# Late weights' halves split in every second step instead of every step

## The chip, the cores and the metric

The kernel runs on one core of a Trainium2 chip. The metric is the device time of one launch in microseconds; lower is better. Engines are named as in the profile: PE (matrix unit, PEld its weight loads), DVE (VectorE), ACT (ScalarE), POOL (GpSimd) and SP (SyncE, which only issues DMAs here).

## The reference

A gated block on 64 sequences of 64 tokens with 128 features (4096 tokens). First an attention part, then a mixture of experts, each added to the input through a tanh gate:

```python
def _L0_xattn_ref(x, enc_output, ...):            # 16 heads of 64
    a = attention(x, x, tgt_mask, sa_wq, sa_wk, sa_wv, sa_wo, sa_bo)
    x = layernorm(x + a, ln1_g, ln1_b)
    a = attention(x, enc_output, src_mask, ca_wq, ca_wk, ca_wv, ca_wo, ca_bo)
    x = layernorm(x + a, ln2_g, ln2_b)
    h = jax.nn.gelu(x @ fc1_w + fc1_b, approximate=False)
    return layernorm(x + h @ fc2_w + fc2_b, ln3_g, ln3_b)

def _L0_ffn_ref(x, ...):                          # 8 experts, top 2, and a shared one
    scores, idx = jax.lax.top_k(jax.nn.sigmoid(x @ Wr.T + rb), 2)
    out = shared expert(x) + sum of scores * expert[idx](x)   # silu(x@Wg.T)*(x@Wu.T)@Wd.T
```

## The kernel before

The tokens form 32 tiles of 128. Each tile goes through self attention (slot "sa") and cross attention (slot "ca"). ORDER puts the 64 slots in a row: sa 0 to 7, then sa and ca in turn (even steps sa, odd steps ca), and the last eight ca alone. Each engine has its own program, written as a loop over the same steps t = -5 to 80, and in a step it works on several slots at different stages: step t holds the scores and the softmax of slot t, the projections q, k, v of slot t+1, the output projection of slot t-2, and, for cross slots, the later stages 5 to 13 (fc1, fc2, layer norms, routing in batches of four tiles, sending rows to the experts). Nothing reorders this at run time: each engine takes its instructions in the written order and waits on semaphores. After the steps come the experts' blocks and the sum.

Products of weights are made with weights in two fp16 halves: a high part (value times 64, rounded) and a low part (what is left). For the weights needed late there are ten jobs (nine expert gate/up matrices and fc1), each of 128x512 fp32. SP loads a job into one of two buffers of the tile `early` (`load_late`, L224 to L226). ACT makes the high part of half a job, 128x256 (`late_high`, L588 to L591, tile `late_hi`), DVE the low part (`late_low`, L740 to L745, tile `late_lo`), so there are 20 halves k. JOB_STEP is 9: before the change the high part of half k stands in step 9+k and its low part in step 10+k, so they run through steps 9 to 28 and 10 to 29, one of each in each step. A load waits until both low parts of the job that held its buffer are done, and stands in every second step from 11 to 25.

In ACT's step the high part comes last, after the copies of q, k and v out of PSUM; the next instruction is `out_high` (L626, tile `a_o_hi`), with which the next step begins. In DVE's step the low part also comes last; the next one is `out_low` (L787, tile `a_o_lo`), then the maximum of the scores (L770, tile `a_top`) and the shift of the scores (L773). Just ahead of it, in an odd step, DVE ends its softmax sums (L778, L783) and the layer norm of the feed-forward (`feed_residual`, L815 to L821, tile `f_z`). POOL, as soon as the reciprocals of the sums are there (L783), multiplies the probabilities by them in two instructions (`probabilities`, L1086, tile `a_prob`). PE turns `a_o_lo` into the output projection at L420, ahead of it the high part's at L416; the weighted sum of the values is L405, and `a_o_hi` waits for its end. In ACT's odd step the gelu (L636) and the first exponential (L641) each load a function table.

Every eighth step, from 25 on, DVE starts a routing batch: the logits at L850 in steps 25, 33, 41, 49; the top two in steps 26, 34, 42, 50; the places at L880 to L887 in steps 27, 35, 43, 51. In the text a step begins where its L770 starts.

Of the kernel before, what the change touches and what calls it, by code (L numbers as in the profile page):

```python
# [40 lines left out]
JOBS = EXP + 2  # L41
JOB_STEP = 9
# [20 lines left out]
def network(nc, net, a, out):  # L63
# [11 lines left out]
    with ExitStack() as ctx:  # L75
# [98 lines left out]
        STEPS = range(-LEAD, NS + 17)  # L174
        X_CHUNKS = ((0, 2), (2, 8), (8, 16), (16, 32))
        BLANK_STEP = {(1 + 2 * e if e < EXP else 8 + e): e for e in range(2 * EXP)}
        UNITS = {66: (0,), 67: (1,), 68: (2,), 69: (3,), 70: (4,), 71: (5, 6), 72: (7,), 73: (8,), 74: (9,), 75: (10,), 76: range(11, 2 * NG)}
        BY_TANH = 4
        halves = lambda k: (k // 2, slice(WCOLS // 2 * (k % 2), WCOLS // 2 * (k % 2) + WCOLS // 2))
# [32 lines left out]
        @block.sync  # L212
        def _(sp):
            x_view = a["x"].rearrange("(n p) d -> p n d", p=P)
            mask_view = a["mask"].rearrange("(n b) s -> n (b s)", b=2)
            y_view = yd[0:2 * TOK].rearrange("(j p n) d -> j p n d", j=2, n=SLOTS)
            out_view = out.rearrange("(n p) d -> p n d", p=P)

            def load_weight(p, w):
                src = a[f"{p}_wo"].rearrange("(c p) n -> p c n", p=P) if w == "wo" else a[f"{p}_{w}"].rearrange("d (c n) -> d c n", n=P)  # L220
                sp.dma_start(raw[w], src).then_inc(w_in[w], 16)

            def load_late(k):
                if k > 1:  # L224
                    sp.wait_ge(w2_lo, 2 * (k - 1))
                sp.dma_start(raw2[:, k % 2], a["late"][:, JOB_ORDER[k]]).then_inc(raw2_in[k % 2], 16)  # L226

            def blank_region(e):
                first, repeats = (e * CAP, CAP // BLK) if e < EXP else (EXP * CAP + (e - EXP) * BLK, 1)
                sp.wait_ge(blank_at, e + 1)  # L230
                for half in range(2):
                    sp.dma_start(net.rows[first:first + repeats * BLK].rearrange("(n s p) c -> s p n c", s=2, p=P)[half],
                                 blank[:, e % 2, half].unsqueeze(1).to_broadcast([P, repeats, ROW])).then_inc(blanks[e % 2], 16)

            def copy_m(c):
                sp.wait_ge(m_done, c + 1)
                sp.dma_start(pay[:, 1, c % PAY, 0:P], pay[:, 0, c % PAY, 0:P]).then_inc(m_copied[c // TQ % 3], 16)

            sp.dma_start(x_all[:, 0:2], x_view[:, 0:2]).then_inc(x_in[0], 16)
            load_weight("sa", "wq")  # L240
            sp.dma_start(x_all[:, 2:8], x_view[:, 2:8]).then_inc(x_in[1], 16)
            for half in range(2):
                sp.dma_start(mask_u8[64 * half:64 * half + SLOTS], mask_view).then_inc(mask_in, 16)
            load_weight("sa", "wk")
            load_weight("sa", "wv")
            for dst, src in net.const_loads():
                sp.dma_start(dst, src).then_inc(const_in, 16)
            load_weight("sa", "wo")
            for n, (first, last) in list(enumerate(X_CHUNKS))[2:]:
                sp.dma_start(x_all[:, first:last], x_view[:, first:last]).then_inc(x_in[n], 16)  # L250
            for w in MATRICES:
                sp.wait_ge(w_lo, 4)
                load_weight("ca", w)
            sp.dma_start(c_all[:].rearrange("p n t -> p (n t)"), a["ctxT"]).then_inc(c_in, 16)
            load_late(0)
            load_late(1)
            sp.dma_start(net.router_raw[:], a["router"]).then_inc(router_in, 16)
            sp.dma_start(net.fc2[:], a["fc2"]).then_inc(late_in, 16)
            sp.dma_start(net.wd[:], a["wd"]).then_inc(late_in, 16)
            for t in STEPS:  # L260
                if t in BLANK_STEP:
                    blank_region(BLANK_STEP[t])
                if t == 9:
                    sp.wait_ge(w_lo, 8)
                    for n in range(4):
                        sp.dma_start(r[:, 8 * n:8 * n + 8], x_view[:, 8 * n:8 * n + 8]).then_inc(x_again[n], 16)
                if (t - JOB_STEP) % 2 == 0 and 2 <= (t - JOB_STEP) // 2 + 1 < JOBS:
                    load_late((t - JOB_STEP) // 2 + 1)
                c = at_stage(t, 9)
                if c is not None:  # L270
                    copy_m(c)
            sp.wait_ge(table_done, 1)
            for n in range(2):
                sp.wait_ge(blanks[n], 32 * EXP)
            sp.wait_ge(w2_lo, 2 * JOBS)
            for n in range(3):
                sp.wait_ge(sent[n], 32 * TQ * len(range(n, NQ, 3)))
            for b in range(NB):
                if b >= XS:
                    sp.wait_ge(scattered[(b - XS) % YS], 32 * ((b - XS) // YS + 1))  # L280
                    sp.wait_ge(row_turned, b - XS + 1)
                row = sp.value_load(table[0:1, 1, b:b + 1], min_val=0, max_val=ROWS - BLK)
                sp.dma_start(xs[:, b % XS], net.rows[bass.ds(row, BLK), :].rearrange("(s p) c -> p s c", p=P)).then_inc(row_in[b % XS], 16)
            for n in range(YS):
                sp.wait_ge(scattered[n], 32 * len(range(n, NB, YS)))
            for g in range(NG):
                for j in range(2):
                    sp.dma_start(y_in[j][:, tiles(g)], y_view[j, :, tiles(g)]).then_inc(y_loaded[g], 16)
            for g in range(NG):
                sp.wait_ge(summed, g + 1)  # L290
                sp.dma_start(out_view[:, tiles(g)], r[:, tiles(g)]).then_inc(stored, 16)
            sp.wait_ge(stored, 16 * NG)
# [290 lines left out]
        def _(act):  # L583
# [4 lines left out]
            def late_high(k):  # L588
                n, cols = halves(k)
                act.wait_ge(raw2_in[n % 2], 16 * (n // 2 + 1))  # L590
                nc.scalar.activation(late_hi[:, JOB_ORDER[n], cols], raw2[:, n % 2, cols], ACT.Copy, scale=WSCALE).then_inc(w2_hi, 1)  # L591
# [84 lines left out]
            for t in STEPS:  # L676
                for p, w in order:
                    if split_at[p, w] == t:
                        split_high(p, w)
                if t == 4:  # L680
                    act.wait_ge(const_in, 16 * net.n_const)
                    nc.scalar.activation(net.gates[:], net.gates_raw[:], ACT.Tanh).then_inc(tanh_done, 1)
                if slot(t - 2):
                    out_high(t - 2)
                c = at_stage(t, 6)
                if c is not None:
                    gelu(c)
                if slot(t + 1):
                    copy_q(t + 1)
                if c is not None and slot(t):  # L690
                    load_exp_table()
                if slot(t):
                    exponential(t, 0)
                    exponential(t, 1)
                q = batch_at(t, 11)
                if q is not None:
                    router_exponential(q)
                if slot(t + 2):
                    tokens_high(t + 2)
                c = at_stage(t, 5)  # L700
                if c is not None:
                    x_high(c)
                if slot(t - 1):
                    copy_probs(t - 1)
                if slot(t + 1):
                    copy_k(t + 1)
                if slot(t + 1):
                    copy_v(t + 1)
                c = at_stage(t, 9)
                if c is not None:  # L710
                    m_high(c, t)
                if 0 <= t - JOB_STEP < 2 * JOBS:
                    late_high(t - JOB_STEP)
                if t == JOB_STEP + 2:
                    act.wait_ge(router_in, 16)
                    nc.scalar.activation(net.router_hi[:], net.router_raw[:], ACT.Copy, scale=WSCALE).then_inc(router_hi_done, 1)
                for u in UNITS.get(t, ()):
                    if u < BY_TANH:
                        gate_tanh(u)
                    else:  # L720
                        silu(u)
# [10 lines left out]
        def _(dve):  # L732
# [217 lines left out]
            for t in STEPS:  # L950
# [7 lines left out]
                n = first_layer_at(t + 5)  # L958
# [37 lines left out]
                c = at_stage(t, 6)  # L996
                if c is not None:
                    feed_residual(c, t)
                if 0 <= t - JOB_STEP - 1 < 2 * JOBS:
                    late_low(t - JOB_STEP - 1)  # L1000
                if t == JOB_STEP + 3:
                    dve.wait_ge(router_hi_done, 1)
                    nc.vector.scalar_tensor_tensor(out=net.router_lo[:], in0=net.router_raw[:], scalar=WSCALE, in1=net.router_hi[:],
# [284 lines left out]
```

## Time and profile before

| | |
|---|---|
| median of 3 runs (lowest, highest) | 874.52 us (872.37, 874.79) |
| profiled execution, its span | 872.26 us, 870.5 us |
| busy: PE, PEld, DVE, ACT, POOL | 776.4, 680.1, 626.7, 601.9, 540.7 us |
| mean granted TensorE clock | 0.968 of full speed |
| attention steps 0 to 63 begin | from 20.7 to 642.0 us of the span, 8.6 to 11.6 us each from step 9 on |

PE's busy time is 89% of the span, but a matmul that waits in PE's pipe also reads as busy, so the bound of a stretch is read from the chain of waits and from the idle time before single instructions, not from the shares.

### The profile page before, as it was taken

What the parts mean: (1) busy time and instruction counts of PE and PEld (TensorE: products, weight loads), DVE (VectorE), ACT (ScalarE), POOL (GpSimd) and SP (SyncE); (2) the same over time, 40 slices, a digit from 0 to 9 for tenths busy, and PEclk for the clock granted to TensorE, in tenths of its full rate; (3) what the DMA queues carried; (4) which work ended last, traced back from release to release, by engine and by line L of the source; (5) the groups of instructions that cost most, each with busy time, mean ns of one, the idle gap of its engine ahead of it and who ended that gap; (6) DMA issues with size and microseconds to landing.
All of it is one profiled execution on the core that took longest, in us unless ns stands there. A gap on an engine that the chain in (4) does not pass through costs nothing.

```text
span 870.5 us, 37255 instructions
## 1 busy us (share of the span) xinstructions
PE 776.4 (89%) x15938; PEld 680.1 (78%) x15938; DVE 626.7 (72%) x1478; ACT 601.9 (69%) x1000; POOL 540.7 (62%) x958
## 2 busy tenths in 40 slices
PE   4889999999999999999999999999985776999950
PEld 3778888888888888899889898898874544899950
DVE  3767778788888977988897887778776555344424
ACT  3667777888888788878888887887884331466630
POOL 2446466666655687678758766766676463377770
PEclk9999999999999999999999999999999798899995
DMA  7594486611100000000000000000000011334328
GB/s 204 215 290 103 102 205 155 164 50 34 31 25 18 13 18 12 7 13 25 6 9 19 18 7 12 18 13 7 12 19 16 19 50 32 86 106 111 108 68 292
DMA packets 75924, 59.05 MB, mean 68 GB/s; under 512 B 6161, under 2 KB 68497, under 8 KB 75505
## 3 DMA queue, kind: packets, MB, share of 16 engines
q1 hardware_dynamic: 71216, 47.21, 19.9%
q0 software_dynamic: 4544, 9.45, 3.2%
q8 instruction: 129, 2.11, 1.0%
q14 instruction: 35, 0.28, 0.1%
HBM read 24.62 MB, written 29.92 MB: 63 GB/s over the span
## 4 chain that ended last, share of the span: by engine, by line
PE 62%; DVE 14%; ACT 13%; issue 5%; POOL 3%; DMA 2%; SPq 0%; POOLq 0%; DVEq 0%
PE ps L33 11%; PE ps L34 10%; PE ps L35 10%; PE ps L405 6%; PE ps L382 5%; PE ps L393 5%; PE ps L416 4%; POOL y_rows L1167 3%; PE ps L420 3%; PE ps L521 3%; PE ps L442 3%; DVE a_o_lo L787 2%; ACT f_h L636 2%; ACT L636 2%; ACT a_prob L617 2%
## 5 line engine op out<-in xcount | busy, mean ns | idle before, releaser
L1086 POOL TENSOR_TENSOR a_prob<-a_prob,a_rtotal 128x512 f32<-128x512 f32 x128 | 134.2, 1069 | 86.2 <-DVE a_rtotal L783 85.7
L787 DVE TENSOR_TENSOR a_o_lo<-ps,a_o_hi 128x1024 f16<-128x1024 f32 x64 | 78.1, 1220 | 51.1 <-ACT a_o_hi L626 51.0
L607 ACT ACTIVATE a_qT<-ps 128x1024 f32<-128x1024 f32 x64 | 65.9, 1029 | 61.4 <-PE ps L35 61.2
L617 ACT ACTIVATE a_prob<-a_prob 128x512 f32<-128x512 f32 x128 | 75.7, 623 | 39.8 <-DVE a_prob L773 39.8
L1167 POOL DMA_INDIRECT y_rows<-a_pT,a_early x78 | 74.7, 957 | 42.6 <-issue 22.3
L773 DVE TENSOR_TENSOR a_prob<-ps,a_top 128x512 f32<-128x512 f32 x128 | 82.5, 686 | 2.2
L382 PEld LDWEIGHTS ps<-a_kT,a_qT 64*64 64x64 f32 x4096 | 73.7, 135 | 12.3 <-issue 8.1
L770 DVE TENSOR_REDUCE a_top<-ps 128x16 f32<-128x1024 f32 x64 | 77.7, 1214 | 7.1 <-PE ps L382 7.1
L382 PE MATMUL ps<-a_kT,a_qT 64*64 64x64 f32 x4096 | 74.1, 219 | 7.0 <-issue 7.0
L1161 POOL DMA_INDIRECT rows<-f_pay,f_at_i x64 | 64.9, 1015 | 21.3 <-issue 15.8
L626 ACT ACTIVATE a_o_hi<-ps 128x1024 f16<-128x1024 f32 x64 | 65.7, 1026 | 17.1 <-PE ps L405 16.7
L778 DVE TENSOR_REDUCE a_total<-a_prob 128x16 f32<-128x1024 f32 x64 | 76.9, 1202 | 0.0
L405 PEld LDWEIGHTS ps<-a_pT,a_v 64*64 64x64 f32 x4096 | 65.6, 135 | 11.3 <-issue 4.2
L405 PE MATMUL ps<-a_pT,a_v 64*64 64x64 f32 x4096 | 74.4, 221 | 0.0
L612 ACT ACTIVATE a_kT<-ps 128x1024 f32<-128x1024 f32 x64 | 65.8, 1028 | 5.9 <-PE ps L35 5.9
L602 ACT ACTIVATE a_v<-ps 128x1024 f32<-128x1024 f32 x64 | 66.1, 1033 | 3.7 <-PE ps L35 3.6
L1048 POOL TENSOR_SCALAR a_in_var<-a_in_mv 128x1 f32<-128x1 f32 x32 | 7.1, 223 | 98.3 <-DVE a_in_mv L753 98.3
L393 PE MATMUL ps<-ident,a_prob 128*128 128x128 f32 x512 | 67.2, 275 | 0.0
L621 ACT ACTIVATE a_pT<-ps 128x1024 f32<-128x1024 f32 x64 | 65.2, 1019 | 2.4 <-PE ps L393 2.0
L931 DVE TENSOR_TENSOR a_prob<-a_qT,ps 128x512 f32<-128x512 f32 x51 | 35.1, 688 | 43.8 <-ACT a_qT L660 43.8
L660 ACT ACTIVATE a_qT<-ps 128x512 f32<-128x512 f32 x51 | 30.5, 597 | 44.6 <-PE ps L35 44.6
L393 PEld LDWEIGHTS ps<-ident,a_prob 128*128 128x128 f32 x512 | 58.8, 143 | 0.1
(220 smaller groups left out, 2812.2 us busy)
## 6 DMA issues: line engine op xcount, KB each, us to landing
rows<-a_early SPq DMA_DIRECT2D x16, 1056.0 KB, 10.3
a_early<-rows SPq DMA_DIRECT2D x39, 132.0 KB, 2.9
a_early<-in_late SPq DMA_DIRECT2D x10, 256.0 KB, 6.0
c_all<-in_ctxT SPq DMA_DIRECT2D x1, 2048.0 KB, 12.7
x_gated<-in_x SPq DMA_DIRECT2D x4, 512.0 KB, 7.7
f_pay<-f_pay SPq DMA_DIRECT2D x32, 64.0 KB, 1.8
x_all<-y_rows SPq DMA_DIRECT2D x8, 256.0 KB, 5.4
c_all<-y_rows SPq DMA_DIRECT2D x8, 256.0 KB, 5.9
```

Of the source, the lines that this page charges most:

```text
L33: nc.tensor.matmul(out, w_hi, x_hi, start=start, stop=False, skip_group_check=True)
L34: nc.tensor.matmul(out, w_hi, x_lo, start=False, stop=False, skip_group_check=True)
L35: return nc.tensor.matmul(out, w_lo, x_hi, start=False, stop=stop, skip_group_check=True)
L382: ins = nc.tensor.matmul(out[cols, r, i, b], qT[rows, 2 * i + c, keys], kT[rows, 2 * i + c, keys], start=False, stop=True, skip_group_chec ...
L393: ins = nc.tensor.transpose(out[:, r, i], prob[:, n % 2, r, i].rearrange("p b s -> p (b s)"), ident[:])
L405: ins = nc.tensor.matmul(out[64 * r:64 * r + 64, b, c8], v[rows, n % 3, 2 * c8 + r], pT[rows, r, i, c], start=True, stop=True, skip_group_ ...
L617: nc.scalar.activation(prob[:, n % 2, r], prob[:, n % 2, r], ACT.Exp, scale=SCALE).then_inc(exp_done, 1)
L770: nc.vector.tensor_reduce(top[:].rearrange("p r g -> p (r g)"), src.rearrange("p r g s -> p (r g) s"), AX.X, ALU.max).then_inc(top_done, 1)
L773: nc.vector.tensor_tensor(prob[:, n % 2, r].rearrange("p i b s -> p (i b) s"), src[:, r], top[:, r].unsqueeze(2).to_broadcast([P, 8, S]), ...
L787: nc.vector.tensor_tensor(o_lo[:].rearrange("p c b s -> p b c s"), pair[2].rearrange("p b (c s) -> p b c s", c=8), o_hi[:].rearrange("p c ...
L1086: nc.gpsimd.tensor_tensor(p, p, rtotal[:, r].unsqueeze(2).to_broadcast([P, 8, S]), ALU.mult).then_inc(prob_done, 1)
L1167: nc.gpsimd.indirect_dma_start(out=yd, out_offset=bass.IndirectOffsetOnAxis(ap=xs[:, b % XS, s, P:P + 1].bitcast(U32), axis=0), in_=ys[:, ...
```

## The change

Three tables of steps take the place of the three conditions. The high part of halves 0 and 1 stays in steps 9 and 10, half k from 2 on goes to step 9+2k, so 13, 15, and so on to 47. The low part of halves 0 and 1 stays in steps 10 and 11, from 2 on it stands two steps after its high part: 15, 17, up to 49. From half 2 on all of them are in odd steps. The loads of jobs 2 to 9 move from steps 11, 13, ..., 25 to 13, 17, ..., 41.

```diff
+        HIGH_STEP = {(JOB_STEP + k if k < 2 else JOB_STEP + 2 * k): k for k in range(2 * JOBS)}
+        LOW_STEP = {t + (1 if k < 2 else 2): k for t, k in HIGH_STEP.items()}
+        LOAD_STEP = {JOB_STEP + 4 * n - 4: n for n in range(2, JOBS)}
...
-                if (t - JOB_STEP) % 2 == 0 and 2 <= (t - JOB_STEP) // 2 + 1 < JOBS:
-                    load_late((t - JOB_STEP) // 2 + 1)
+                if t in LOAD_STEP:
+                    load_late(LOAD_STEP[t])
...
-                if 0 <= t - JOB_STEP < 2 * JOBS:
-                    late_high(t - JOB_STEP)
+                if t in HIGH_STEP:
+                    late_high(HIGH_STEP[t])
...
-                if 0 <= t - JOB_STEP - 1 < 2 * JOBS:
-                    late_low(t - JOB_STEP - 1)
+                if t in LOW_STEP:
+                    late_low(LOW_STEP[t])
```

PE's and POOL's programs are the same in both kernels; ACT and DVE have as many instructions as before. The diff adds three lines, so the changed kernel's line numbers are higher by three there.

DVE at the end of an even step with a low part (step 20), before:

```order
L778 TENSOR_REDUCE a_total<-a_prob 128x16
L783 RECIPROCAL a_rtotal<-a_total 128x16
L803 TENSOR_SCALAR x_all<-x_all,a_mv,a_rstd 128x128
L846 TENSOR_TENSOR x_all<-ps,x_all 128x128
L744 SCALAR_TENSOR_TENSOR late_lo<-a_early,late_hi 128x256
L787 TENSOR_TENSOR a_o_lo<-ps,a_o_hi 128x2x8x64
L770 TENSOR_REDUCE a_top<-ps 128x16
```

and in the changed kernel:

```order
L781 TENSOR_REDUCE a_total<-a_prob 128x16
L786 RECIPROCAL a_rtotal<-a_total 128x16
L806 TENSOR_SCALAR x_all<-x_all,a_mv,a_rstd 128x128
L849 TENSOR_TENSOR x_all<-ps,x_all 128x128
L790 TENSOR_TENSOR a_o_lo<-ps,a_o_hi 128x2x8x64
L773 TENSOR_REDUCE a_top<-ps 128x16
```

The low part is gone from it, as from each even step from 12 to 28 (and from step 13).

DVE at the end of an odd step without a low part (step 31), before:

```order
L783 RECIPROCAL a_rtotal<-a_total 128x16
L803 TENSOR_SCALAR x_all<-x_all,a_mv,a_rstd 128x128
L815 TENSOR_TENSOR f_z<-ps,c_all 128x128
L817 BN_STATS f_st3<-f_z 128x6
L819 BN_AGGR f_mv3<-f_st3 128x2
L821 SCALAR_TENSOR_TENSOR f_z<-f_z,f_mv3,gate_gain 128x128
L787 TENSOR_TENSOR a_o_lo<-ps,a_o_hi 128x2x8x64
L770 TENSOR_REDUCE a_top<-ps 128x16
```

and in the changed kernel:

```order
L786 RECIPROCAL a_rtotal<-a_total 128x16
L806 TENSOR_SCALAR x_all<-x_all,a_mv,a_rstd 128x128
L818 TENSOR_TENSOR f_z<-ps,c_all 128x128
L820 BN_STATS f_st3<-f_z 128x6
L822 BN_AGGR f_mv3<-f_st3 128x2
L824 SCALAR_TENSOR_TENSOR f_z<-f_z,f_mv3,gate_gain 128x128
L747 SCALAR_TENSOR_TENSOR late_lo<-a_early,late_hi 128x256
L790 TENSOR_TENSOR a_o_lo<-ps,a_o_hi 128x2x8x64
L773 TENSOR_REDUCE a_top<-ps 128x16
```

The low part now stands between the feed-forward's norm and `a_o_lo`, and likewise in each odd step from 31 to 49.

## Rows read from the trace of the kernel before

**Rows 1.** The page's chain that ended last, share of the span by engine.

```profile
PE 62%; DVE 14%; ACT 13%; issue 5%; POOL 3%; DMA 2%; SPq 0%; POOLq 0%; DVEq 0%
```

**Rows 2.** Windows, steps 19-20, 39-40, 47-48, 25-28, 33-36, 41-44: stretch, length, busy by engine.

```profile
199.79:219.68 19.89, 19.60 (x467) 17.27 (x465) 17.04 (x39) 16.71 (x28) 13.11 (x27) 1.00 0.12 33
400.44:419.68 19.24, 18.67 (x451) 16.63 (x448) 15.36 (x36) 16.23 (x26) 16.89 (x30) 1.00 0.07 20
479.32:499.02 19.70, 19.70 (x472) 17.68 (x470) 15.74 (x36) 16.41 (x26) 15.72 (x28) 1.00 0.06 20
260.30:301.74 41.44, 38.74 (x916) 33.84 (x914) 37.50 (x100) 33.70 (x56) 26.22 (x51) 1.00 0.04 13
341.25:381.20 39.95, 39.21 (x935) 34.81 (x932) 34.82 (x96) 32.61 (x52) 25.91 (x51) 1.00 0.02 7
419.68:460.08 40.40, 40.09 (x950) 35.61 (x948) 35.11 (x95) 32.81 (x52) 25.47 (x50) 1.00 0.03 7
```

**Rows 3.** Chain of waits at the end of step 19: start, us, what.

```profile
208.59 1.18 DVE late_lo L744
```

**Rows 4.** Timeline of DVE, then of POOL, end of step 19: start, us, instruction.

```profile
208.51 1.27 DVE L744 SCALAR_TENSOR_TENSOR late_lo<-a_early,late_hi 128x256 f16<-128x256 f32 x1
...
207.36 2.13 POOL L1086 TENSOR_TENSOR a_prob<-a_prob,a_rtotal 128x512 f32<-128x512 f32 x2
```

**Rows 5.** Timeline of DVE, then of POOL, step 10; in brackets idle before.

```profile
119.70 0.42 DVE L744 SCALAR_TENSOR_TENSOR late_lo<-a_early,late_hi 128x256 f16<-128x256 f32 x1
...
119.70 2.33 POOL L1086 TENSOR_TENSOR a_prob<-a_prob,a_rtotal 128x512 f32<-128x512 f32 x2 [3.47 <-DVE a_rtotal L783]
```

**Rows 6.** PE's timeline: L420 after step 19, and after step 39.

```profile
210.96 0.62 PE L420 MATMUL ps<-a_hi_sa_wo,a_o_lo 128*128 128x128 f16 x8 [0.25 <-DVE a_o_lo L787]
...
411.20 0.61 PE L420 MATMUL ps<-a_hi_sa_wo,a_o_lo 128*128 128x128 f16 x8
```

**Rows 7.** Timeline of DVE, then of POOL, end of step 39.

```profile
408.89 0.35 DVE L821 SCALAR_TENSOR_TENSOR f_z<-f_z,f_mv,gate_gain 128x128 f32<-128x128 f32 x1
409.16 1.22 DVE L787 TENSOR_TENSOR a_o_lo<-ps,a_o_hi 128x1024 f16<-128x1024 f32 x1
...
408.02 2.13 POOL L1086 TENSOR_TENSOR a_prob<-a_prob,a_rtotal 128x512 f32<-128x512 f32 x2
```

**Rows 8.** DVE's timeline, end of step 20.

```profile
217.51 0.58 DVE L744 SCALAR_TENSOR_TENSOR late_lo<-a_early,late_hi 128x256 f16<-128x256 f32 x1
218.54 1.23 DVE L787 TENSOR_TENSOR a_o_lo<-ps,a_o_hi 128x1024 f16<-128x1024 f32 x1 [0.44 <-ACT a_o_hi L626]
```

**Rows 9.** Timeline of ACT, then of PE, end of step 20.

```profile
217.11 0.46 ACT L591 ACTIVATE late_hi<-a_early 128x256 f16<-128x256 f32 x1
217.48 1.02 ACT L626 ACTIVATE a_o_hi<-ps 128x1024 f16<-128x1024 f32 x1
...
216.25 1.16 PE L405 MATMUL ps<-a_pT,a_v 64*64 64x64 f32 x64
```

**Rows 10.** Chain of waits through steps 26 and 27: their low parts.

```profile
279.93 1.03 DVE late_lo L744
...
290.65 1.18 DVE late_lo L744
```

**Rows 11.** DVE's timeline, end of step 25.

```profile
268.85 1.22 DVE L821 SCALAR_TENSOR_TENSOR f_z<-f_z,f_mv,gate_gain 128x128 f32<-128x128 f32 x1
269.99 0.41 DVE L744 SCALAR_TENSOR_TENSOR late_lo<-a_early,late_hi 128x256 f16<-128x256 f32 x1
270.33 1.21 DVE L787 TENSOR_TENSOR a_o_lo<-ps,a_o_hi 128x1024 f16<-128x1024 f32 x1
```

**Rows 12.** Timeline of DVE, then of POOL, end of step 35.

```profile
370.94 0.35 DVE L821 SCALAR_TENSOR_TENSOR f_z<-f_z,f_mv,gate_gain 128x128 f32<-128x128 f32 x1
...
369.11 2.04 POOL L1086 TENSOR_TENSOR a_prob<-a_prob,a_rtotal 128x512 f32<-128x512 f32 x2
```

**Rows 13.** The page's DMA issues: KB each, us to landing.

```profile
a_early<-in_late SPq DMA_DIRECT2D x10, 256.0 KB, 6.0
```

## The prediction

> **What bounds the kernel now.** First the page's chain that ended last: PE carries 62% of it, DVE 14% and ACT 13% [rows 1]. An average over stages says little about the steps that change, so the next view is a table of windows, two steps at a time. From step 29 on the splits are over (only the last low part is left, in step 29). There an odd step and the even one behind it take 19.24 us; four such pairs outside the routing batches (31-32, 37-38, 39-40, 45-46) agree within 0.01 us, and one of them stands in [rows 2]. Through them the chain of waits runs on PE alone. With a high and a low part in each step a pair, 19-20, takes 19.89 us [rows 2], 0.65 us more, and there the chain leaves PE: it runs from ACT's gelu over its tables to DVE's sums and norms, and has the low part of the odd step in it with 1.18 us [rows 3].
>
> Why it costs 1.18 us is read in the timelines. In step 10 a low part that starts together with POOL's first product takes 0.42 us [rows 5]; in step 19 it takes 1.27 us, for it starts at 208.51, while POOL's two products run from 207.36 to 209.49 [rows 4]: the second one is under way, and the low part ends 0.29 us behind it. So it is held until the product that runs has ended. The even step's low part is also partly held (0.58 us), yet DVE still idles 0.44 us after it until ACT's a_o_hi is there [rows 8]. So in the pair it is the odd step's low part that the others wait for: PE's L420 waits 0.25 us for a_o_lo behind it, and after step 39, without a low part, it does not wait [rows 6].
>
> **The change, part by part**, counted against the profiled execution (872.26 us, of which 870.5 us are the span).
>
> (a) *Even steps 12 to 24 lose both parts: 0 us.* The low part had DVE's 0.44 us of idle time behind it, as said. The high part in step 20 ran to 217.57; a_o_hi began at 217.48, as the engine overlaps neighbours by some 0.1 us, but PE's L405, for which a_o_hi waits, ended only at 217.41 [rows 9]. Without the high part ACT could begin 0.07 us sooner at most. Were PE not late next, a_o_hi could begin where the high part began, 217.48 - 217.11 = 0.37 us sooner, in each of the four steps 18 to 24: bound -1.5 us. Steps 11 to 16 lie on PE in the chain of waits; nothing comes back there.
>
> (b) *Steps 25 to 28, the first routing batch, lose the parts of 26 and 28: -0.8 us.* Here DVE is the bound: the chain has step 26's low part with 1.03 us [rows 10]. What is late next is ACT, whose exponential in step 27 follows its table load and not DVE, so not all of it comes back. The four steps take 41.44 us; the two later batches, with no parts, take 39.95 and 40.40 us [rows 2]. To 39.95 I add what still stands in steps 25 and 27. In step 25 the feed-forward's norm, not the low part, is held by POOL (1.22 us instead of 0.35), and the low part adds 270.33 - 269.99 = 0.34 us [rows 11]. In step 27 the same 0.34, by (e). That gives 40.63, so -0.8 us. Bounds: -0.4 us on the base of 40.40 (41.08 us), -1.5 us if the two parts hid.
>
> (c) *Steps 31, 37, 39 and 45 gain a high and a low part: +2.6 us.* The high part, 0.46 us in [rows 9], comes ahead of a_o_hi on ACT; its cover is that a_o_hi in an odd step's end is needed only by DVE's a_o_lo, which is late behind the low part. The low part meets POOL as in step 19: in step 39 the place where it will start is 409.16, 1.14 us behind the start of POOL's products (408.02 to 410.15) [rows 7]; in step 19 it was 208.51 - 207.36 = 1.15 us [rows 4]. So I take the full 1.18 us. PE has room for part of it: a_o_lo ended at 409.16 + 1.22 = 410.38 and L420 began at 411.20 [rows 6, 7], 0.82 us later. The rest, and the shift of the scores behind it, makes the pair one of 19.89 us instead of 19.24: +0.65 us, four times. Bounds: 0 if the low part is not held (0.34 us, inside PE's 0.82), +1.18 us each if nothing absorbs.
>
> (d) *Step 47: +0.3 us.* Its pair already takes 19.70 us [rows 2], so up to 19.89 it is +0.2, and at most +0.65.
>
> (e) *The odd steps of the later batches: +1.7 us.* In 33, 41 and 49 the logits come as in step 25, so 0.34 us each, together +1.0 (bound 0, where PE is late anyhow). In 35 and 43 the norm before the place of the low part runs from 370.94 to 371.29, and POOL's products ended at 369.11 + 2.04 = 371.15 [rows 12]: nothing holds the low part there, so 0.34 us each, +0.7. The other end is step 27 before, 1.18 us [rows 10], so +2.4 for both; I take the nearer row, since step 27 was shifted by step 26's low part, which goes.
>
> (f) *Loads on SP: 0 us.* They land in 6.0 us [rows 13], and the high part follows four steps, some 40 us, after the load's step. A load waits for a low part of its own step; behind it on SP stand the blank rows and copies of finished tiles, which POOL reads steps later. If that cover went, ACT's high part would wait, and the whole step with it.
>
> Sum: 0 - 0.8 + 2.6 + 0.3 + 1.7 + 0 = +3.8 us, or 876.1 us for the profiled execution. The profiled execution lies 2.26 us below the median of the three runs, at their low end; against the median of 874.52 us it is 878.3 us. The forecast's own range: the bounds that are likely to meet give +1.5 (more back in (a) and (b)) to +6.2 us (held low parts in (e), +0.65 in (d)).
>
> **Rivals.** *The low part is not held in the new steps.* It would need to start ahead of POOL's second product, which begins near 409.1 in step 39, or behind it. Then (c) and (d) fall to 0 inside PE's 0.82 us, and -0.8 + 1.7 = +0.9 us are left: 875.4 us, no change. For it: the margin is only about 0.1 us, and lows of 0.41 us occur in [rows 11]. Against: the reciprocal on DVE releases both POOL's product and the path to the low part, so the distance (1.14 and 1.15 us) is fixed by the same instructions. The Trainium skill, "SBUF — State Buffer", section "Who interferes with whom", says that a VectorE instruction with two SBUF inputs and a GpSimd one that reads SBUF exclude each other for a whole instruction, and that the order of issue decides who blocks. By that rule a low part which began first would cost POOL, not DVE, and the sum would be this rival's; [rows 5] look like that case.
>
> *The even step's parts are what fills the pair (faster).* Place: steps 17 to 28. Price: if two parts of each kind per pair are too much but one of each fits the room of the pair, then each of the four pairs from 17 to 24 falls from 19.89 to 19.24, -2.6 us, the batch falls from 41.44 to the mean of the free ones, 40.18, -1.26 us, and the new steps cost nothing: -3.9 us, 870.6 us. It decides as soon as the odd low part's hold stays under PE's 0.82 us. Against it speak DVE's idle time behind the even low part [rows 8] and the 1.18 us in the chain [rows 3].
>
> *Held in the batches too (slower still).* If steps 27, 35 and 43 hold the low part for 1.18 us as step 27 did, (b) is 0 and (e) is 1.0 + 2.4: +6.3 us, 880.8 us.
>
> **How the numbers follow.** A difference of 0.3%, 2.6 us, is about what a measurement of this kernel can tell from no change. Chances: forecast 0.58, not held 0.27, faster 0.07, held in the batches 0.08. In the forecast's own spread some 0.08 of its 0.58 lie below +2.6 us. Slower: 0.50 + 0.08 = 0.58; same: 0.27 + 0.08 = 0.35; faster 0.07. The predicted time is 878.3 us. The range goes from 873.5 (the low end of the runs, 872.37, with some +1.1, which holds the not held case) to 881.0 us (the highest run, 874.79, with +6.2), and leaves out the faster case and the tails.
>
> **What would show it.** Right: low parts of about 1.27 us in steps 31, 37, 39, 45 and 47, pairs of 19.9 us there, L420 waiting for a_o_lo; 17 to 24 as long as before; steps 25 to 28 near 40.6 us. Wrong: low parts near 0.42 us there with pairs of 19.24 (not held), pairs in 17 to 24 shorter by over 0.3 us (the even parts mattered), or step 35 with a low part over 1 us.

## The result and the profile after

| | before | after |
|---|---|---|
| median of 17 runs (lowest, highest) | 874.54 us (867.87, 876.31) | 877.51 us (873.15, 880.51) |
| profiled execution, its span | 872.26 us, 870.5 us | 876.87 us, 875.1 us |
| mean granted TensorE clock | 0.968 | 0.971 |

The ratio of the times is 1.0038, with a 95% interval of 1.0023 to 1.0054: the changed kernel is slower, by some 3.3 us (2.0 to 4.7). The interval does not reach 1.

The page's chain that ended last, share of the span by engine, answers to [rows 1]:

```profile
PE 57%; ACT 16%; DVE 15%; issue 5%; POOL 3%; DMA 2%; SPq 0%; POOLq 0%; DVEq 0%
```

PE's share fell from 62% to 57%, ACT's rose from 13% to 16%: more of the program is paced by the chain through ACT and DVE. Where that is, the windows of the changed kernel tell (stretch, length, busy us of PE, PEld, DVE, ACT and POOL with instruction counts, granted clock, DMA share, GB/s). The lines are steps 19-20, 25-28, 31-32, 33-36, 39-40, 41-44, 47-48, and 17 to 24 as a whole; [rows 2] has the same steps before, but for 31-32 and 17-24.

```profile
200.85:220.75 19.90, 19.61 (x467) 17.29 (x465) 16.55 (x38) 16.52 (x27) 12.94 (x27) 1.00 0.07 20
261.10:302.17 41.07, 38.54 (x916) 33.81 (x914) 35.55 (x98) 33.56 (x56) 26.42 (x51) 1.00 0.05 13
322.46:342.35 19.89, 19.61 (x467) 17.29 (x465) 16.52 (x37) 16.51 (x27) 16.16 (x30) 1.00 0.07 20
342.35:384.16 41.81, 39.57 (x935) 34.81 (x933) 36.36 (x98) 33.36 (x54) 26.02 (x51) 1.00 0.05 13
404.05:424.06 20.01, 18.85 (x447) 16.38 (x445) 16.60 (x37) 16.63 (x27) 16.17 (x30) 1.00 0.06 20
424.06:465.06 41.00, 40.23 (x953) 35.76 (x952) 35.59 (x96) 33.23 (x54) 25.55 (x50) 1.00 0.05 13
484.94:505.28 20.34, 19.42 (x467) 17.35 (x465) 16.52 (x37) 16.52 (x27) 15.39 (x28) 1.00 0.06 19
180.64:261.10 80.46, 78.72 (x1866) 69.94 (x1864) 66.12 (x146) 66.34 (x105) 51.77 (x108) 1.00 0.09 25
```

These two, 31-32 and 17 to 24, before:

```profile
322.02:341.25 19.23, 19.23 (x467) 17.34 (x464) 15.35 (x36) 16.22 (x26) 16.22 (x30) 1.00 0.07 21
179.71:260.30 80.59, 78.60 (x1863) 69.64 (x1860) 68.53 (x150) 67.25 (x109) 52.34 (x108) 1.00 0.11 32
```

Three things are to be seen. Steps 19-20 have lost the even step's two parts and take 19.90 us, as before (19.89). Steps 17 to 24 take 80.46 us; before they took 80.59. And 31-32, which took 19.23 us before, as long as the free pair in [rows 2], now takes 19.89: one high and one low part in the odd step are enough for the whole of the slow pair. Which of the two does it, the first run below tells.

The low parts by their source line, with shortest, median and longest duration in ns:

```profile
L747 DVE SCALAR_TENSOR_TENSOR late_lo<-a_early,late_hi x20: 410/842/1268, 119.8 to 515.0; 128x256 f16<-128x256 f32 x20
```

Ten of the 20 take 1265 to 1268 ns, those of steps 17, 19, 21, 23, 29, 31, 37, 39, 45 and 47. The other ten, among them all seven in odd steps of routing batches (25, 27, 33, 35, 41, 43, 49), take 410 to 420 ns. Step 31 close up, in the timelines of DVE, POOL and PE (start, us, instruction, idle before in brackets):

```profile
330.92 0.35 DVE L824 SCALAR_TENSOR_TENSOR f_z<-f_z,f_mv,gate_gain 128x128 f32<-128x128 f32 x1
331.18 1.27 DVE L747 SCALAR_TENSOR_TENSOR late_lo<-a_early,late_hi 128x256 f16<-128x256 f32 x1
332.37 1.21 DVE L790 TENSOR_TENSOR a_o_lo<-ps,a_o_hi 128x1024 f16<-128x1024 f32 x1
...
330.04 2.12 POOL L1089 TENSOR_TENSOR a_prob<-a_prob,a_rtotal 128x512 f32<-128x512 f32 x2
...
333.64 0.62 PE L423 MATMUL ps<-a_hi_sa_wo,a_o_lo 128*128 128x128 f16 x8 [0.26 <-DVE a_o_lo L790]
```

It is [rows 4] over again: the low part starts 1.14 us behind the start of POOL's two products, ends 0.29 us behind their end (330.04 + 2.12 = 332.16, and 331.18 + 1.27 = 332.45), and PE waits 0.26 us for `a_o_lo`, where after step 39 before it did not wait [rows 6].

From step to step, the trace of after against that of before gives this account:

| steps | difference, us |
|---|---|
| 9 to 16 | +0.8 |
| 17 to 24 | -0.1 |
| 25 to 28 | -0.4 |
| pairs 31-32, 37-38, 39-40, 45-46 | +0.65, +0.65, +0.77, +0.64 |
| pair 47-48 | +0.64 |
| 33, 41, 49 | +0.33, +0.35, +0.34 |
| 35, 43 | +1.51, +0.26 |
| others up to 63 | +0.1 |
| behind the start of step 63 | -1.9 |
| together | +4.6 |

So the attention steps lost 6.5 us in this pair of executions, and 1.9 us of it came back at the end, in code that the change does not touch. Windows from step 63 to the end and of a part of it, before:

```profile
642.00:870.50 228.50, 165.16 (x1471) 140.57 (x1470) 115.42 (x307) 96.10 (x234) 127.40 (x169) 0.88 0.29 85
667.00:705.00 38.00, 25.74 (x156) 17.75 (x155) 24.32 (x104) 13.08 (x30) 17.84 (x35) 0.78 0.07 22
```

and after:

```profile
648.53:875.10 226.57, 162.53 (x1471) 138.72 (x1470) 115.29 (x307) 96.32 (x234) 127.46 (x169) 0.90 0.29 86
667.30:705.30 38.00, 22.46 (x173) 16.55 (x174) 26.11 (x110) 15.32 (x36) 18.56 (x39) 0.91 0.06 19
```

PE has the same 1471 matmuls behind step 63 in both, but in the 38 us shown the granted clock is 0.78 in one and 0.91 in the other. Both means lie between the two levels, 2.4 GHz (1.00) and 1.2 GHz (0.50), so the clock changes between them there. The profiled executions of the six experiments below, whose instructions behind step 63 are the same, spread from 227.6 to 230.7 us there. A difference of 1.9 us is within such a spread, so it is put down to these two executions and not to the change; the runs, +3.3 us, are the better measure of the whole, the steps the better measure of the parts.

### The profile page after: what moved, and what is told of

The parts are those of the page before. It is cut to its first block, busy times and chain, and to the rows that moved or that the text cites. A ratio compares the mean times of both kernels' runs of the same rounds, so it can differ in the third digit from the quotient of the medians.

```text
span 875.1 us, 37255 instructions
## 1 busy us (share of the span) xinstructions
PE 775.5 (89%) x15938; PEld 677.8 (77%) x15938; DVE 627.5 (72%) x1478; ACT 602.9 (69%) x1000; POOL 539.2 (62%) x958
## 4 chain that ended last, share of the span: by engine, by line
PE 57%; ACT 16%; DVE 15%; issue 5%; POOL 3%; DMA 2%; SPq 0%; POOLq 0%; DVEq 0%
PE ps L33 10%; PE ps L34 9%; PE ps L35 9%; PE ps L408 6%; PE ps L396 4%; PE ps L385 4%; PE ps L419 3%; PE ps L524 3%; POOL y_rows L1170 3%; ACT L639 2%; ACT L644 2%; PE ps L423 2%; ACT f_h L639 2%; ACT a_prob L620 2%; DVE a_o_lo L790 2%
## 5 line engine op out<-in xcount | busy, mean ns | idle before, releaser
L1089 POOL TENSOR_TENSOR a_prob<-a_prob,a_rtotal 128x512 f32<-128x512 f32 x128 | 132.3, 1055 | 88.8 <-DVE a_rtotal L786 88.2
```

What stands on the lines that cost most here:

```text
L1089: nc.gpsimd.tensor_tensor(p, p, rtotal[:, r].unsqueeze(2).to_broadcast([P, 8, S]), ALU.mult).then_inc(prob_done, 1)
```

## The experiments

The theory to test: what costs is the **place** of the low part, between the norm and `a_o_lo` in an odd step, because POOL's second product is under way there and holds it. Its rivals: that a pair with both an even and an odd part simply has **too much work** in it, that the high part on **ACT** costs the time, or that the hold is DVE's own **length of work** behind the norm. Each run is set against the kernel before on the same chip.

**Moving the low part forward in the same odd step.** In the changed kernel, from the end of DVE's step to the place behind the residual's norm, ahead of the products:

```diff
                 if slot(t - 2):
                     residual(t - 2)
+                if t in LOW_STEP:
+                    late_low(LOW_STEP[t])
                 if slot(t + 2):
                     tokens_low(t + 2)
...
                     feed_residual(c, t)
-                if t in LOW_STEP:
-                    late_low(LOW_STEP[t])
```

> The changed kernel with the low part moved inside DVE's step: from behind the feed-forward's norm to right behind the residual, ahead of tokens_low, where DVE idles some 1.25 us in an odd step for ACT's xc_hi, and POOL runs short instructions, not its products. Theory (the low part costs because POOL's second product holds it on DVE's path): pairs 17 to 24 and 31-32, 37-40, 45-48 take 19.24 us like pairs without parts, steps 25 to 28 about 40.2; against the kernel before 4 x -0.65 - 1.2 = -3.8 us, ratio about 0.9957, and some 7 us under the changed kernel. Rival (what costs is that odd steps are ACT's long ones with gelu and tables, so any extra high or low part there lengthens the pair): pairs stay at 19.9 us, ratio 1.003 to 1.004 as the changed kernel.

Measured: 872.13 us against 875.07, ratio 0.9963 (0.9945 to 0.9981). Its low parts by source line:

```profile
L747 DVE SCALAR_TENSOR_TENSOR late_lo<-a_early,late_hi x20: 391/393/394, 119.3 to 502.1; 128x256 f16<-128x256 f32 x20
```

its windows for 17 to 24 and 31-32:

```profile
181.91:259.64 77.73, 77.40 (x1857) 69.53 (x1855) 63.00 (x146) 66.20 (x105) 51.22 (x108) 1.00 0.10 26
319.84:339.08 19.24, 19.24 (x467) 17.34 (x465) 15.98 (x38) 16.50 (x27) 16.12 (x30) 1.00 0.07 21
```

and DVE's timeline of step 31 at the new place:

```profile
323.45 0.39 DVE L747 SCALAR_TENSOR_TENSOR late_lo<-a_early,late_hi 128x256 f16<-128x256 f32 x1
324.78 0.29 DVE L768 TENSOR_TENSOR a_xc_lo<-ps,a_xc_hi 128x128 f16<-128x128 f32 x1 [0.94 <-ACT a_xc_hi L601]
```

All 20 low parts are short, DVE still idles 0.94 us behind one for ACT, and the pairs fall to the free pair's 19.24 us. Nothing else moved, the high parts on ACT included, so the place of the low part makes the whole of the 0.65 us, and ACT is cleared. Steps 17 to 24 fall by 80.46 - 77.73 = 2.7 us, so the same price was in the kernel before, too.

**Low parts in even steps, high parts left in odd ones.**

```diff
-        LOW_STEP = {t + (1 if k < 2 else 2): k for t, k in HIGH_STEP.items()}
+        LOW_STEP = {t + 1: k for t, k in HIGH_STEP.items()}
```

> The changed kernel with each low part one step behind its high part instead of two, so from half 2 on in even steps 14 to 48; loads and high parts as in the changed kernel. Theory: in even steps DVE idles 1.4 us before a_o_lo, so even a held low part (0.6 to 1.3 us) is hidden; pairs 19.24 us, except the batches' even steps 18+8n (26, 34, 42), where DVE is the bound and the low part adds up to 1.0 us each. Against the kernel before -2.6 -0.6 +1.2 = about -2 us, ratio 0.998. Rival (odd steps are long through the high part on ACT): pairs stay near 19.9 us, ratio 1.003 to 1.004.

Measured: 871.11 us against 875.07, ratio 0.9960 (0.9942 to 0.9978). Windows of 31-32 and of 25-28:

```profile
317.47:336.70 19.23, 19.23 (x466) 17.34 (x464) 15.99 (x37) 16.51 (x27) 16.45 (x30) 1.00 0.12 33
257.40:297.32 39.92, 38.58 (x918) 33.96 (x916) 35.99 (x97) 33.29 (x54) 25.98 (x51) 1.00 0.05 12
```

and DVE's timeline, end of step 32:

```profile
334.20 0.42 DVE L747 SCALAR_TENSOR_TENSOR late_lo<-a_early,late_hi 128x256 f16<-128x256 f32 x1
335.56 1.23 DVE L790 TENSOR_TENSOR a_o_lo<-ps,a_o_hi 128x1024 f16<-128x1024 f32 x1 [0.94 <-ACT a_o_hi L629]
```

The even step has 0.94 us of idle time on DVE behind its low part, and the pair is free. In a batch an even step with a low part does lengthen: 26, 34 and 42 take 10.55 us, where after, without it, 26 takes 9.51. But the odd step behind gives it back in two of the three: 27 and 43 take 9.69 and 9.70 instead of 10.8 to 11.1, and only 35 keeps 10.61. This return was not in my expectation of 0.998, which the run undercut.

**How much of it is the work?** The low part with 8 columns instead of 256, in the changed kernel's own places; the other columns' low halves are cleared once and left out of the products:

```diff
-                nc.vector.scalar_tensor_tensor(out=late_lo[:, j, cols], in0=raw2[:, n % 2, cols], scalar=WSCALE, in1=late_hi[:, j, cols],
+                few = slice(cols.start, cols.start + 8)
+                nc.vector.scalar_tensor_tensor(out=late_lo[:, j, few], in0=raw2[:, n % 2, few], scalar=WSCALE, in1=late_hi[:, j, few],
...
+                if t == 0:
+                    nc.vector.memset(late_lo, 0.0)
```

> The changed kernel with a low part of 8 of the 256 columns of each half, in the same places (the rest of late_lo is cleared once, in step 0, where DVE idles; so the low halves of the late weights are left out but for those columns). Theory (hold): the small instruction still waits for POOL's second product, so it ends only some 0.2 to 0.25 us sooner; pairs about 19.65 us in place of 19.89, and against the kernel before +1 to +2 us, ratio 1.001 to 1.0025. Rival (the work of 256 columns is what costs): 0.06 us on the path, pairs 19.24 us, ratio about 0.996.

Measured: 876.11 us against 875.07, ratio 1.0015 (0.9995 to 1.0034). Low parts by source line:

```profile
L748 DVE SCALAR_TENSOR_TENSOR late_lo<-a_early,late_hi x20: 153/582/1009, 120.6 to 511.0; 128x8 f16<-128x8 f32 x20
```

Step 31 in the timelines of DVE and POOL:

```profile
330.29 1.01 DVE L748 SCALAR_TENSOR_TENSOR late_lo<-a_early,late_hi 128x8 f16<-128x8 f32 x1
...
329.15 2.13 POOL L1092 TENSOR_TENSOR a_prob<-a_prob,a_rtotal 128x512 f32<-128x512 f32 x2
```

and the window of 31-32:

```profile
321.58:341.31 19.73, 19.59 (x467) 17.28 (x465) 16.47 (x38) 16.50 (x27) 16.21 (x30) 1.00 0.07 20
```

Left alone, the 8 columns take 0.15 us, 0.26 us less than 256 (the shortest of each line). Held, they take 1.01 and end 0.02 us behind the product's end (329.15 + 2.13 = 331.28). The pair gains only 0.16 us by losing 97% of the work. So the price is time held and not time worked.

**An instruction with one input in the low part's place.** Statistics of the same 256 columns, with the same waits and signals around it; the low halves are cleared once and left out of the products:

```diff
+        low_stats = sb("low_stats", [P, 2, 6])
...
-                nc.vector.scalar_tensor_tensor(out=late_lo[:, j, cols], in0=raw2[:, n % 2, cols], scalar=WSCALE, in1=late_hi[:, j, cols],
-                                               op0=ALU.mult, op1=ALU.subtract).then_inc(w2_lo, 1)
+                nc.vector.bn_stats(low_stats[:, k % 2, :], raw2[:, n % 2, cols]).then_inc(w2_lo, 1)
...
+                if t == 0:
+                    nc.vector.memset(late_lo, 0.0)
```

> The changed kernel with the low part replaced by bn_stats over the same 128x256 inputs, in the same places: one input from SBUF and a tiny output in place of two inputs (late_lo is cleared once, in step 0; so the low halves of the late weights are left out). Theory (two VectorE inputs from SBUF against POOL's product is what holds): it is not held, 0.3 to 0.4 us each, inside PE's room of 0.82 us; pairs 19.24 us, steps 25 to 28 near 40.6, ratio about 0.997. Rival (any VectorE instruction beside POOL's products is slowed, or the place alone counts): 1.2 us each, pairs 19.9 us, ratio 1.003 to 1.004.

Measured: 875.6 us against 875.07, ratio 1.0001 (0.9985 to 1.0017). Timelines of DVE and POOL, step 31:

```profile
328.38 0.35 DVE L824 SCALAR_TENSOR_TENSOR f_z<-f_z,f_mv,gate_gain 128x128 f32<-128x128 f32 x1
328.65 0.42 DVE L748 BATCH_NORM_STATS2 a_low_stats<-a_early 128x6 f32<-128x256 f32 x1
...
327.51 2.12 POOL L1091 TENSOR_TENSOR a_prob<-a_prob,a_rtotal 128x512 f32<-128x512 f32 x2
```

and the windows of 31-32 and 33-36:

```profile
319.93:339.17 19.24, 19.24 (x466) 17.34 (x464) 15.75 (x37) 16.50 (x27) 16.09 (x30) 1.00 0.07 21
339.17:381.09 41.92, 39.56 (x935) 34.81 (x932) 36.24 (x97) 33.34 (x54) 25.76 (x51) 1.00 0.05 13
```

At the same distance behind the products' start (1.14 us) an instruction of 0.42 us runs through the second product unhindered, and the pair is free. With the 8 columns this settles what the hold is: it does not depend on the work, but on the kind of instruction. Nor is it the small output (6 numbers a row) that lets this one through, for the one with 8 columns was held. The Trainium skill, "SBUF — State Buffer", section "Who interferes with whom", says that it is the VectorE instruction with two SBUF inputs that shuts out, and is shut out by, a GpSimd one that reads SBUF; both runs agree with it (1.01 us held with two inputs, 0.42 us not held with one).

The time of this run missed what I expected: I had 0.997 in mind and it came out even. The batches were left out of my expectation: 33, 41 and 49 still take 11.15, 11.52 and 11.15 us, step 35 takes 12.41, and 25-28 take 40.60. In the steps from 25 on it is the rival "not held" of the prediction acted out, which had +0.9 us; but here the odd low parts of 17 to 24 are freed as well, and these steps take 77.88 us, 2.7 less than before. In this trace step 35 (+1.7) and steps 9 to 16 (+1.0) took that back.

**The kernel before, with the low parts of odd steps moved forward.** Both parts stay in every step; even steps keep theirs at the end.

```diff
                 if slot(t - 2):
                     residual(t - 2)
+                if 0 <= t - JOB_STEP - 1 < 2 * JOBS and t % 2 == 1:
+                    late_low(t - JOB_STEP - 1)
...
-                if 0 <= t - JOB_STEP - 1 < 2 * JOBS:
+                if 0 <= t - JOB_STEP - 1 < 2 * JOBS and t % 2 == 0:
                     late_low(t - JOB_STEP - 1)
```

> The kernel before, with a high and a low part in every step up to 28 and 29 as it was, but in odd steps the low part stands right behind the residual, ahead of tokens_low; in even steps it stays last. Theory (only the place of the odd low part against POOL's products counts, not how many steps the parts are spread over): pairs 17 to 24 take 19.24 us, steps 25 to 28 some 40 us (step 26 keeps its low part, step 27 is the shorter for it); against the kernel before 4 x -0.65 - 1.4 = -4 us, ratio 0.9955, like the two versions that spread the parts and place the low part well. Rival (two parts of each kind in a pair are too many, so spreading is needed for the gain): pairs 19.6 to 19.9 us, ratio 0.999 to 1.

Measured: 870.96 us against 874.61, ratio 0.9970 (0.9947 to 0.9994). The window of 19-20:

```profile
198.16:217.40 19.24, 19.24 (x467) 17.35 (x465) 16.25 (x39) 16.82 (x28) 12.98 (x27) 1.00 0.13 35
```

Two high and two low parts fit in a pair of 19.24 us. So the kernel before had no need to spread them over more steps: "too much work in a pair" falls with this run. Steps 25 to 28 missed my expectation of some 40 us, with 40.97: step 26 keeps its low part and its 10.56 us, and step 27 fell only from 10.87 to 10.73.

**The change as written, one step later: all parts in even steps.**

```diff
-        HIGH_STEP = {(JOB_STEP + k if k < 2 else JOB_STEP + 2 * k): k for k in range(2 * JOBS)}
+        HIGH_STEP = {(JOB_STEP + k if k < 2 else JOB_STEP + 1 + 2 * k): k for k in range(2 * JOBS)}
...
-        LOAD_STEP = {JOB_STEP + 4 * n - 4: n for n in range(2, JOBS)}
+        LOAD_STEP = {JOB_STEP + 4 * n - 3: n for n in range(2, JOBS)}
```

> The changed kernel with everything from half 2 on one step later: high parts in even steps 14 to 48, low parts two steps behind in even steps 16 to 50, loads in 14, 18, ..., 42. Still one half in every second step, low part two steps behind its high part. Theory (in even steps DVE idles behind the low part): pairs 19.24 us in 17 to 24 and 31 to 48, the batches' steps 26, 34, 42, 50 about 10.55 us instead of 9.52 and the steps behind them about 9.7 instead of 10.8; ratio 0.996 to 0.997, some 6 us under the changed kernel. Rival (spreading over twice the steps is itself what costs, through loads or ACT): ratio 1.002 to 1.004.

Measured: 870.71 us against 874.61, ratio 0.9957 (0.9937 to 0.9978). The window of 31-32:

```profile
319.38:338.62 19.24, 19.24 (x467) 17.35 (x465) 15.68 (x38) 16.54 (x27) 16.41 (x30) 1.00 0.11 33
```

Steps 17 to 24 take 78.15 us, and all three batches have the give and take seen above (10.55 us in the even step, 9.68 in the odd one behind). With the same spreading, a shift by one step turns a loss of 0.4% into a gain of 0.4%. The four versions that keep the low part away from the products in odd steps have ratios of 0.9957 to 0.9970 with intervals that overlap: all beat both kernels, and they are not told apart.

## Why the prediction was right, and where it was off

The direction came out as forecast, and the size nearly: +3.8 us in the sum, +3.3 us in the runs. But the sum hides misses that went both ways.

**(a) Even steps from 12 on: 0 us.** Right for 17 to 24, which changed by -0.1 us although eight parts left them. DVE's idle time behind the even low part [rows 8] was the evidence, and the rival "the even step's parts fill the pair" falls by it and by the run that keeps both parts in each step. Steps 9 to 16, also forecast at 0, took 0.8 us more (75.45 instead of 74.65). PE's three pauses there, of which the last section tells, were longer by 0.25, 0.21 and 0.22 us, together 0.7; no run took them away, so that they are the cause is not shown. Nor is it shown to be chance: in the traces the two kernels with a part in every step take 74.65 and 74.80 us there, and the six with spread parts 75.2 to 75.6.

**(b) The first batch: -0.8 us forecast, -0.4 measured.** Step 26 gave back 1.05 us, as its 1.03 in the chain [rows 10] said, and step 27 took 0.23 more: together the -0.8 of the forecast. The miss is step 28, which took 0.45 more. PE pauses in it, in before:

```profile
301.30 0.28 PE L382 MATMUL ps<-a_kT,a_qT 64*64 64x64 f32 x4 [0.76 <-issue]
```

and after:

```profile
301.77 0.28 PE L385 MATMUL ps<-a_kT,a_qT 64*64 64x64 f32 x4 [1.24 <-issue]
```

In the eight traces step 28 takes 8.84 or 8.85 us where this pause is 0.52 to 0.76 us (five of them), and 9.18 to 9.29 where it is 1.12 to 1.24 (three), whatever parts stand in the step. So the step of the sum was sound, and that its other bound, 41.08 us on the base of 40.40, meets the 41.07 measured is luck. What I had not seen is that an even low part of a batch is largely paid back by the odd step behind it when that has no low part of its own (10.55 + 9.69 in two of the runs, 9.51 + 10.8 to 11.1 without the even one); with one there is no such return (10.56 + 10.87 before).

**(c) Steps 31, 37, 39 and 45: +2.6 us forecast, +2.7 measured.** This is the step on which the forecast rested, and it held in each detail: 1.27 us for the low part, the same 1.14 us behind the products' start, PE's wait of 0.26 us, pairs of 19.88 or 19.89 us (39-40 took 20.01, with one of PE's longer pauses, 0.88 us, in it). The rival "not held" falls: the distance did not vary by the 0.1 us that it needed, in any of the ten.

**(d) Step 47: +0.3 us forecast, +0.64 measured.** I took the pair's 19.70 us [rows 2] as already holding most of the price. That was wrong as far as the pair's length goes. Its low part was held for 1.27 us as forecast, but how much of the 0.64 us is its price is not shown: in the changed kernel PE also pauses for 0.92 us in step 47, where before it does not pause in this pair, and the two runs whose low part is not held there take as long or longer (20.56 us with the early low part, 20.30 with one input). That the figure is close to the 0.65 of my bound proves nothing.

**(e) Odd steps of the later batches: +1.7 us forecast, +2.8 measured.** 33, 41, 49 and 43 came as forecast (+0.33, +0.35, +0.34, +0.26), with low parts of 0.41 us that nothing holds, so "held in the batches too" falls as I had put it. Step 35 failed: +1.51 us instead of +0.34. Its low part was not held either. What was held is shown by DVE's timeline, then POOL's, in step 35 of before:

```profile
365.98 0.29 DVE L765 TENSOR_TENSOR a_xc_lo<-ps,a_xc_hi 128x128 f16<-128x128 f32 x1 [0.70 <-ACT a_xc_hi L598]
...
368.93 0.22 DVE L883 TENSOR_TENSOR f_one_hot<-f_one_hot,f_at 128x64 f32<-128x64 f32 x1
...
368.48 0.65 POOL L1141 TENSOR_TENSOR f_rstdm<-f_varm,half_neg 128x1 f32<-128x1 f32 x1
```

and of after:

```profile
367.69 0.29 DVE L768 TENSOR_TENSOR a_xc_lo<-ps,a_xc_hi 128x128 f16<-128x128 f32 x1 [0.98 <-ACT a_xc_hi L601]
...
370.75 0.82 DVE L886 TENSOR_TENSOR f_one_hot<-f_one_hot,f_at 128x64 f32<-128x64 f32 x1
...
373.83 0.41 DVE L747 SCALAR_TENSOR_TENSOR late_lo<-a_early,late_hi 128x256 f16<-128x256 f32 x1
...
370.45 2.04 POOL L1089 TENSOR_TENSOR a_prob<-a_prob,a_rtotal 128x512 f32<-128x512 f32 x2
```

Before, POOL was still busy with small instructions when the reciprocal came, and its products began at 369.11 [rows 12], 0.18 us behind the start of `f_one_hot`. After, DVE had waited 0.28 us longer for ACT (0.98 instead of 0.70), POOL was free by then, the products began 0.30 us ahead of `f_one_hot`, and that small product of the routing took 0.82 us instead of 0.22. These 0.60 us, the 0.28 of waiting and 0.26 at the norm's `f_z` behind them (0.61 us instead of 0.35) make up nearly all of the excess of 1.17. The same hold appears in step 43 of the run with the early low part (11.93 us), and in step 35 of the one-input run (12.41) and of the run on the kernel before (11.93), which has no split part near it. So this is an alignment that a few tenths of a us switch, and no fixed price of the change. PE's pause ahead of step 35 was 0.29 us longer in after (last section), which fits the 0.28 us, and the other traces agree: it is 0.83 to 1.12 us in the three with the hold in step 35, and 0.54 to 0.65 in four of the five without. The fifth, with 0.93, has a low part in step 34, which moves DVE by about 1 us. No run changed the pause alone, and in step 43 of the run with the early low part the hold came without one just ahead.

**(f) Loads: 0 us.** Right; they land in 2.8 us where it was 6.0 [rows 13].

So the steps of the profiled execution lost 6.5 us, where the sum was 3.8. Of the excess of 2.7 us 1.2 stand in step 35, 0.8 in steps 9 to 16, 0.4 in (b) and 0.3 in (d), all of them places where PE's pauses differ between the two traces. That the runs show only +3.3 us would follow if most executions miss one or the other; only one execution of each kernel has a trace, so this stays open. The close agreement of the sum with the runs is thus partly luck; what is shown is the sign and (c).

## What to carry to other kernels

Filler work on VectorE that reads two inputs from SBUF belongs where GpSimd does not run a long instruction on SBUF data: the same 0.41 us were free at one place of a step and cost a pair of steps 0.65 us at another, while taking away 97% of the columns won only 0.16 us. Before thinning work out over more steps, look at which of its places has idle time behind it; here the even half of the parts cost nothing outside the first routing batch, and the change spread the costly half further. When a measured sum agrees with a forecast, go through its terms: two here were off by a factor of two and one step by more than four, at places where pauses and alignment differ between the traces.

## What the hardware showed that was not expected

- Very short instructions are held in full, too: 8 columns for 1.01 us, a 128x64 product for 0.82 instead of 0.22 us. For the latter, a start 0.18 us ahead of GpSimd's product or 0.30 us behind its start made the difference.
- PE pauses now and then without an engine or a semaphore that it waits for ("issue" in the view). From step 10 to step 45 there are seven such pauses of 0.25 to 1.24 us in the traces of both kernels, at the same seven places in PE's order; from the fourth on they are some 60 us apart. Their length differs between the executions. The one ahead of step 35, on PE's timeline of before:

```profile
360.37 0.34 PE L382 MATMUL ps<-a_kT,a_qT 64*64 64x64 f32 x8 [0.56 <-issue]
```

and of after:

```profile
362.09 0.34 PE L385 MATMUL ps<-a_kT,a_qT 64*64 64x64 f32 x8 [0.85 <-issue]
```

  The seven add up to 4.7 us before and 6.2 us after. The traces hold a strong hint at the cause. In all eight, each such pause of 0.2 us or more between 20 and 650 us of the span (126 in all) ends 1.2 to 1.65 us behind the end of a 16 KB packet of the DMA queue q8, which the page calls "instruction"; these packets come one for some 126 matmuls, and the pauses stand only where PE's order reaches a new one. So PE seems to wait for its own program there. No run tested it, and why some packets come too late is not shown. The pauses are of the size of the effects studied here, so steps have to be compared one by one, and a single trace's total is a poor judge of a change of 0.4%.
